# Retention's scores in pairs of head groups, its value products one group at a time, other load parts and new orders on every engine

### What is the reference?

```python
x = x + 0.5 * moe(layernorm(x))       # 15 experts, the top 3 weighted, and one shared expert
x = x + retention(layernorm(x))
x = x + 0.5 * moe(layernorm(x))
x = x + 0.5 * fp4_ffn(layernorm(x))   # blockwise FP4 rounding of x, h and the weights
x = x + differential_attention(layernorm(x))
x = x + 0.5 * fp4_ffn(layernorm(x))

# moe
scores = softmax(xt @ gate_w.T); topk_w, topk_idx = top_k(scores, 3)
comb = zeros((T, 15)).at[arange(T)[:, None], topk_idx].add(topk_w / sum(topk_w))
h = einsum('td,efd->etf', xt, fc1_w) + fc1_b
a = gelu(h[..., F:]) * h[..., :F] * geglu_mult
y = einsum('etd,te->td', einsum('etf,edf->etd', a, fc2_w) + fc2_b, comb)

# retention, 8 heads of 16
Q, K = xpos(X @ W_Q), xpos(X @ W_K, downscale=True); V = X @ W_V
scores = einsum('bhsd,bhtd->bhst', Q, K) * D     # D: powers of gamma, causal
Y = einsum('bhst,bhtv->bhsv', scores, V)
out = silu(X @ W_G) * (groupnorm(Y) * gn_weight + gn_bias) @ W_O
```

### Which lines change?

The loads: `fc1` in six parts rather than five, `fc2` in four rather than three; the constants split in `small` (loaded first, on ScalarE's queue) and `later`; the selection matrix is no longer loaded but made by ScalarE in three pieces from a 15-column table in `small`.

```diff
-FC1_PARTS = [(0, 2), (2, 5), (5, 9), (9, 13), (13, SLOTS)]
-FC2_PARTS = [(0, 5), (5, 11), (11, SLOTS)]
+FC1_PARTS = [(0, 2), (2, 4), (4, 7), (7, 11), (11, 14), (14, SLOTS)]
+FC2_PARTS = [(0, 4), (4, 8), (8, 12), (12, SLOTS)]
+SEL_PART = 5
...
-    def act_sel(self, act):
-        act.wait_ge(self.sel_in, 32)
-        act.activation(self.env.sel[:, :], self.sel[:, :], ACT.Copy).then_inc(self.sel_done, 1)
+    def act_sel(self, act, k):
+        a, b = SEL_PART * k, SEL_PART * (k + 1)
+        act.wait_ge(self.small_in, 16)
+        act.activation(self.env.sel[:, a:b, :],
+                       self.env.small[0:2 * E, SMALL["expert"]][:, a:b].unsqueeze(2).to_broadcast([2 * E, SEL_PART, P]),
+                       ACT.Copy).then_inc(self.sel_done, 1)
```

```diff
-    def pe_score(self, pe, c, g):
-        u = GROUPS * c + g
-        if g == 0:
+    def pe_score(self, pe, c, p):
+        if p == 0:
...
-        elif g > 1:
-            pe.wait_ge(self.masked, u - 1)
-        bank, rows = (self.a_bank, self.b_bank)[g % 2], slice(32 * g, 32 * (g + 1))
+        else:
+            pe.wait_ge(self.masked, GROUPS * c + 2)
         for t in range(CT):
             cols = slice(t * P, (t + 1) * P)
-            ins = pe.matmul(bank[:, t * CN:(t + 1) * CN].rearrange("p (k n) -> p k n", k=2),
-                            self.KT[rows, cols], self.Q2[rows, :, cols], start=True, stop=True)
-        ins.then_inc(self.scored, 1)
+            for g, bank in ((2 * p, self.a_bank), (2 * p + 1, self.b_bank)):
+                rows = slice(32 * g, 32 * (g + 1))
+                ins = pe.matmul(bank[:, t * CN:(t + 1) * CN].rearrange("p (k n) -> p k n", k=2),
+                                self.KT[rows, cols], self.Q2[rows, :, cols], start=True, stop=True)
+                if t == CT - 1:
+                    ins.then_inc(self.scored, 1)
```

The start and the late stages on TensorE:

```diff
-        self.pe_keep(pe, 7, 18)
+        self.pe_keep(pe, 7, 22)
         moe.pe_turn_x(pe, 0)
-        self.pe_keep(pe, 7, 2)
+        self.pe_keep(pe, 7, 3)
         moe.pe_gate_up(pe, 0, 0)
+        moe.pe_gate_up(pe, 0, 1)
         moe.pe_logits(pe, 0)
-        moe.pe_gate_up(pe, 0, 1)
-        self.pe_keep(pe, 7, 10)
+        self.pe_keep(pe, 7, 4)
+        moe.pe_down(pe, 0, 0)
+        moe.pe_gate_up(pe, 0, 2)
+        moe.pe_gate_up(pe, 0, 3)
+        moe.pe_down(pe, 0, 1)
+        self.pe_keep(pe, 7, 6)
         moe.pe_turn_comb(pe, 0)
...
-        self.pe_keep(pe, 4, 21)
+        self.pe_keep(pe, 4, 9)
         fp4.pe_turn_h(pe, 0)
         self.pe_keep(pe, 4, 3)
         fp4.pe_down(pe, 0)
-        fp4.pe_turn_h(pe, 1)
-        self.pe_keep(pe, 4, 3)
-        fp4.pe_down(pe, 1)
+        self.pe_keep(pe, 4, 14)
         diff.pe_turn_x(pe, 0)
...
-        self.pe_keep(pe, 4, 74)
+        self.pe_keep(pe, 4, 51)
         diff.pe_turn_a(pe, 0)
         self.pe_keep(pe, 4, 2)
         diff.pe_out(pe, 0)
-        self.pe_keep(pe, 4, 18)
+        self.pe_keep(pe, 4, 12)
         diff.pe_turn_a(pe, 1)
```

More of the change, by code:

```diff
@@ L41, with columns @@
 TIE_UP = 1.0 + 2.0 ** -22
-FC1_PARTS = [(0, 2), (2, 5), (5, 9), (9, 13), (13, SLOTS)]
-FC2_PARTS = [(0, 5), (5, 11), (11, SLOTS)]
[L48 to L53, removed]
+FC1_PARTS = [(0, 2), (2, 4), (4, 7), (7, 11), (11, 14), (14, SLOTS)]
+FC2_PARTS = [(0, 4), (4, 8), (8, 12), (12, SLOTS)]
+SEL_PART = 5
+def columns(*widths):
+    at, out = 0, {}
+    for name, n in widths:
+        out[name] = slice(at, at + n)
+        at += n
+    return out
+SMALL = columns(("ident", P), ("gateT", E), ("b1", 2 * SLOTS), ("mult", SLOTS), ("sfc2b", 1), ("expert", E))
+LATER = columns(("even", 2), ("ln", 2), ("lam", 4 * SD), ("gn", 2 * P))
 def wait(eng, sem, value):
@@ L464, in pe_gate_up @@
                 pe.wait_ge(self.lo_done, c + 1)
[L465 to L470, removed]
+            for k, (a, b) in enumerate(FC1_PARTS):
+                if (c == 0 and a <= i < b) or (c == 1 and a == i):
+                    pe.wait_ge(load.fc1_lo, k + 1)
         for half, out in ((1, bank[:, 0:CN]), (0, bank[:, CN:])):
@@ L482, in pe_weights @@
             pe.wait_ge(self.comb_done, c + 1)
-            if c == 0:
-                pe.wait_ge(self.load.sel_done, 1)
+        if c == 0:
+            pe.wait_ge(self.load.sel_done, min(e + 1, E - 1) // SEL_PART + 1)
         wait(pe, self.a_done, E * c + e)
         for k in range(min(2, E - e)):
-            ins = pe.matmul(self.w_bank[:, k * CN:(k + 1) * CN], self.env.sel[:, (e + k) * P:(e + k + 1) * P],
+            ins = pe.matmul(self.w_bank[:, k * CN:(k + 1) * CN], self.env.sel[:, e + k, :],
                             self.comb2[:, c % 2, :], start=True, stop=True)
@@ L1491, in pe_program @@
         moe.pe_down(pe, 0, 15)
+        moe.pe_turn_comb(pe, 1)
+        moe.pe_gate_up(pe, 1, 0)
         moe.pe_gate_up(pe, 1, 1)
@@ L1500, in pe_program @@
         moe.pe_gate_up(pe, 1, 4)
-        moe.pe_down(pe, 1, 2)
-        moe.pe_weights(pe, 1, 2)
         ret.pe_turn(pe, 0)
         moe.pe_gate_up(pe, 1, 5)
-        ret.pe_values(pe, 0)
-        moe.pe_gate_up(pe, 1, 6)
         ret.pe_project(pe, 0, 0)
         ret.pe_project(pe, 0, 1)
+        ret.pe_values(pe, 0)
+        moe.pe_weights(pe, 1, 2)
+        moe.pe_down(pe, 1, 2)
+        moe.pe_down(pe, 1, 3)
+        ret.pe_turn_qk(pe, 0)
+        moe.pe_gate_up(pe, 1, 6)
+        ret.pe_state(pe, 0)
@@ L1509, in pe_program @@
         moe.pe_gate_up(pe, 1, 7)
+        ret.pe_score(pe, 0, 0)
         moe.pe_weights(pe, 1, 4)
-        moe.pe_down(pe, 1, 3)
         moe.pe_down(pe, 1, 4)
         moe.pe_down(pe, 1, 5)
+        ret.pe_value(pe, 0, 0)
+        ret.pe_score(pe, 0, 1)
+        ret.pe_value(pe, 0, 1)
         moe.pe_gate_up(pe, 1, 8)
-        ret.pe_turn_qk(pe, 0)
+        ret.pe_value(pe, 0, 2)
+        moe.pe_weights(pe, 1, 6)
+        moe.pe_gate_up(pe, 1, 9)
+        ret.pe_value(pe, 0, 3)
+        moe.pe_weights(pe, 1, 8)
@@ L1516, in pe_program @@
+        moe.pe_gate_up(pe, 1, 10)
+        moe.pe_gate_up(pe, 1, 11)
+        moe.pe_gate_up(pe, 1, 12)
         moe.pe_down(pe, 1, 6)
         moe.pe_down(pe, 1, 7)
[L1518 to L1528, removed]
@@ L1577, in pe_program @@
[L1577 to L1583, removed]
+        moe.pe_gate_up(pe, 2, 5)
+        ret.pe_turn(pe, 1)
+        moe.pe_gate_up(pe, 2, 6)
+        moe.pe_weights(pe, 2, 2)
+        ret.pe_project(pe, 1, 0)
+        ret.pe_values(pe, 1)
+        ret.pe_project(pe, 1, 1)
+        moe.pe_weights(pe, 2, 4)
+        moe.pe_gate_up(pe, 2, 7)
@@ L1594, in pe_program @@
-        moe.pe_weights(pe, 2, 8)
-        ret.pe_out(pe, 1)
-        moe.pe_gate_up(pe, 2, 13)
+        ret.pe_score(pe, 1, 1)
+        ret.pe_value(pe, 1, 0)
+        moe.pe_gate_up(pe, 2, 12)
+        moe.pe_down(pe, 2, 4)
+        ret.pe_value(pe, 1, 1)
+        moe.pe_down(pe, 2, 5)
+        moe.pe_gate_up(pe, 2, 13)
+        ret.pe_value(pe, 1, 2)
+        moe.pe_weights(pe, 2, 8)
+        moe.pe_gate_up(pe, 2, 14)
+        ret.pe_value(pe, 1, 3)
+        moe.pe_down(pe, 2, 6)
         moe.pe_down(pe, 2, 7)
@@ L1599, in pe_program @@
         moe.pe_down(pe, 2, 9)
+        self.pe_keep(pe, 4, 1)
+        moe.pe_weights(pe, 2, 10)
+        moe.pe_gate_up(pe, 2, 15)
+        moe.pe_weights(pe, 2, 12)
+        moe.pe_gate_up(pe, 2, 16)
         moe.pe_down(pe, 2, 10)
+        ret.pe_turn_z(pe, 1)
         moe.pe_down(pe, 2, 11)
-        moe.pe_weights(pe, 2, 10)
-        moe.pe_turn_x(pe, 3)
[L1604 to L1608, removed]
+        moe.pe_down(pe, 2, 12)
@@ L1609, in pe_program @@
+        ret.pe_out(pe, 1)
+        moe.pe_weights(pe, 2, 14)
+        moe.pe_down(pe, 2, 13)
+        fp4w.pe_turn_gate_up(pe)
+        fp4w.pe_turn_down(pe)
+        moe.pe_down(pe, 2, 14)
+        moe.pe_down(pe, 2, 15)
+        moe.pe_down(pe, 2, 16)
+        moe.pe_turn_x(pe, 3)
+        moe.pe_turn_y(pe, 2)
+        moe.pe_logits(pe, 3)
         moe.pe_gate_up(pe, 3, 0)
-        moe.pe_weights(pe, 2, 12)
-        moe.pe_logits(pe, 3)
         moe.pe_gate_up(pe, 3, 1)
         moe.pe_gate_up(pe, 3, 2)
-        moe.pe_down(pe, 2, 14)
@@ L1640, in pe_program @@
+        moe.pe_down(pe, 3, 7)
         moe.pe_gate_up(pe, 3, 10)
+        moe.pe_down(pe, 3, 8)
+        moe.pe_weights(pe, 3, 8)
+        moe.pe_down(pe, 3, 9)
         moe.pe_gate_up(pe, 3, 11)
-        moe.pe_down(pe, 3, 7)
-        moe.pe_down(pe, 3, 8)
+        moe.pe_down(pe, 3, 10)
+        moe.pe_gate_up(pe, 3, 12)
         fp4.pe_turn_x(pe, 0)
-        moe.pe_gate_up(pe, 3, 12)
-        moe.pe_weights(pe, 3, 8)
         moe.pe_gate_up(pe, 3, 13)
-        moe.pe_down(pe, 3, 9)
+        moe.pe_weights(pe, 3, 10)
@@ L1686, in pe_program @@
         diff.pe_values(pe, 0)
-        self.pe_keep(pe, 4, 4)
+        fp4.pe_turn_h(pe, 1)
+        self.pe_keep(pe, 4, 3)
+        fp4.pe_down(pe, 1)
+        self.pe_keep(pe, 4, 24)
         diff.pe_turn_x(pe, 1)
@@ L1801, in act_program @@
         moe.act_gelu(act, 2, 5)
+        ret.act_xt(act, 1)
         moe.act_gelu(act, 2, 6)
-        ret.act_square(act, 1)
```

(54 more changed lines are left out.)

439 lines of the change are left out of this document (203 added, 236 removed).

### Where does the old version spend its time?

One profiled execution on the slowest core, in us unless ns is written; L12 is line 12 of the kernel. 1 busy time (PEld: TensorE's weight loads), 2 busy tenths in 40 slices (PEclk: granted clock), 3 DMA queues, 4 the chain that ended last, 5 costly groups with the idle time before them and its releaser, 6 DMA issues.

```text
span 245.9 us, 3383 instructions; the slowest of 8 cores (236.9 to 245.9 us)
## 1 busy us (share of the span) xinstructions
PE 228.6 (93%) x1171; PEld 161.5 (66%) x1171; DVE 170.5 (69%) x452; ACT 95.3 (39%) x186; POOL 35.1 (14%) x37
## 2 busy tenths in 40 slices
PE   8949999999999995999999999998989999689995
PEld 3527888877889863788988878773456543443453
DVE  1672878896513546655476869649987999878980
ACT  2486373447102114581234753434233503136221
POOL 1436201316004002220401010001002000011000
PEclk9986999999955586799799999999999999799999
DMA  6998000000000000000000000000000000000000
GB/s 108 273 326 267 15 0 0 1 3 0 4 0 0 0 0 0 0 3 0 4 0 0 0 4 0 1 3 0 0 0 0 3 0 0 0 1 3 0 21 21
DMA packets 3642, 6.52 MB, mean 27 GB/s; under 512 B 366, under 2 KB 2188, under 8 KB 3626
## 3 DMA queue, kind: packets, MB, share of 16 engines
q1 hardware_dynamic: 3626, 6.31, 9.0%
HBM read 6.05 MB, written 0.26 MB: 26 GB/s over the span
## 4 chain that ended last, share of the span: by engine, by line
PE 63%; DVE 24%; ACT 4%; issue 4%; DMA 2%; POOL 1%; SPq 1%; ACTq 0%; DVEq 0%; POOLq 0%
PE bank L537 14%; PE bank L74 8%; PE bank L75 7%; PE bank L76 7%; PE bank L487 6%; PE bank L762 4%; PE bank L735 3%; DMA X<-in_x 2%; PE bank L639 2%; PE bank L1161 2%; DVE diff_products L1278 2%; PE bank L474 2%; DVE diff_products L1324 1%; DVE fp_h_v L869 1%; DVE diff_scores L1286 1%
## 5 line engine op out<-in xcount | busy, mean ns | idle before, releaser
L495 ACT ACTIVATE moe_gelu<-bank,small 128x256 f32<-128x256 f32 x68 | 31.8, 473 | 62.5 <-PE bank L76 60.4
L1432 PE MATMUL bank<-ones 128*128 128x512 bf16 x220 | 54.3, 394 | 1.1 <-DVE moe_chosen L349 1.1
L74 PE MATMUL bank<-moe_xh,fc1h 128*128 128x256 f32 x126 | 45.8, 363 | 0.2 <-DVE moe_gated L508 0.2
L537 PE MATMUL bank<-moe_act,fc 128*128 128x256 f32 x136 | 41.5, 417 | 0.0
L508 DVE SCALAR_TENSOR_TENSOR moe_gated<-bank,small,moe_gelu 128x256 f32<-128x256 f32 x60 | 28.4, 479 | 16.5 <-ACT moe_gelu L495 16.3
L516 DVE SCALAR_TENSOR_TENSOR moe_act<-bank,small,moe_gated 128x256 f32<-128x256 f32 x60 | 28.1, 480 | 16.7 <-PE bank L487 9.0
L1432 PEld LDWEIGHTS bank<-ones 128*128 128x128 bf16 x220 | 22.2, 101 | 25.4 <-issue 4.4
L76 PE MATMUL bank<-moe_xl,fc1h 128*128 128x256 f32 x126 | 38.0, 301 | 0.0
L75 PE MATMUL bank<-moe_xh,fc1l 128*128 128x256 f32 x126 | 38.0, 301 | 0.0
L74 PEld LDWEIGHTS bank<-moe_xh,fc1h 128*128 128x128 f32 x126 | 26.5, 210 | 4.9 <-issue 1.7
L75 PEld LDWEIGHTS bank<-moe_xh,fc1l 128*128 128x128 f32 x126 | 26.5, 210 | 1.5 <-issue 0.8
(11 more groups left out here) (211 smaller groups left out, 315.5 us busy)
## 6 DMA issues: line engine op xcount, KB each, us to landing
load_fc<-in_fc1T SPq DMA_DIRECT2D x3, 512.0 KB, 11.2
fc<-in_fc2T SPq DMA_DIRECT2D x2, 384.0 KB, 11.8
ret_rope<-in_rope SPq DMA_DIRECT2D x1, 512.0 KB, 10.0
load_fc<-in_fc1T SPq DMA_DIRECT2D x1, 384.0 KB, 7.8
ret_attn_w<-in_attnW SPq DMA_DIRECT2D x1, 384.0 KB, 13.8
fp4w_gate_up<-in_wgu SPq DMA_DIRECT2D x1, 384.0 KB, 10.2
fc<-in_fc2T SPq DMA_DIRECT2D x1, 320.0 KB, 9.6
X<-in_x SPq DMA_DIRECT2D x2, 128.0 KB, 4.2
```

Source lines behind the costliest of these rows:

```text
L74: pe.matmul(out, w_hi, x_hi, start=start, stop=False)
L495: act.activation(self.GS[:, g % self.GATES, :], self.gx_bank[g % 2][:, 0:CN], ACT.Gelu, bias=self.env.b1[:, i, 1:2]).then_inc(self.gelu_do ...
L537: pe.matmul(y, env.fc2[:, i * P:(i + 1) * P], self.A[:, g % self.ACTS, :], start=(i == 0), stop=(i == SLOTS - 1)).then_inc(self.y_step, 1)
L1432: pe.matmul(self.env.banks[bank][:, 0:4 * P].rearrange("p (k n) -> p k n", k=4), ones, ones.unsqueeze(1).to_broadcast([P, 4, P]), start=Tr ...
```

### How fast was the old version?

| | |
|---|---|
| Time, median of 3 | 246.35 us (244.1, 246.35, 259.83) |
| The profiled execution's own time | 247.66 us |
| Its span on the slowest core (0) | 245.9 us |
| Spans of the 8 cores | 236.9 to 245.9 us |
| PE busy | 228.6 us (93%), x1171, of which 54.3 us are the 220 products on ones |
| DVE, ACT, POOL busy | 170.5 (69%), 95.3 (39%), 35.1 us (14%) |
| Chain that ended last | PE 63%, DVE 24%, ACT 4%, issue 4%, DMA 2% |
| Loaded and stored | 6.52 MB, nearly all within the first 25 us |

### Faster or slower?

The edit saved 3.2% of the run time.

The changed kernel takes 238.1 us (four runs, 238.07 to 238.13) against 246.08 us; the ratio is 0.9681, interval 0.9597 to 0.9766.

The account below looks back on a forecast made before the run. The prediction took TensorE and its clock to bound the first two thirds, VectorE the late stages. It summed 246.35 - 4 - 3 - 1.5 = 237.9, say 238 us, 8 times in 10 within 231 to 246.

Parts of the forecast that it names:

- The clock behind the block of value products: Retention: after 24 narrow instructions TensorE runs at clock 0.51 for 16.40 us, losing 8 us; 4 us taken as gain.
- The discount for cores that keep their clock: Retention: only 4 of the 8 us lost were counted, because cores differ and only the slowest sets the end.
- puts each group's value products between full-width expert products: Retention: the new placing of the value products was to win back clock, 4 us taken of 8 us lost.
- The turn from the first to the third layer without its gap: Between expert layers: TensorE idles 3.0 of 13.00 us; turning the input while expert products remain gains 3 us.
- The start: Kernel start: TensorE idles 3.3 of 8.00 us; experts not waiting behind routing and no selection matrix load gain 1.5 us.
- The late stages: Kernel end: VectorE busy 44.81 of 50.00 us, its work stays; staggered batch halves give 0.5 us either way, counted as nothing.
- The rival: Split narrow products still lower the clock elsewhere, new late semaphore waits: 252 us; slower by over 2% given 0.10.
- the three forecast terms: Gains subtracted from the old time: 4 us at the value products, 3 us at the turn, 1.5 us at the start.

### Why the time came out as forecast, and which steps did not hold

The main cause of the 8 us is TensorE's clock at the retention stage. The value products there (scores times V) have 16 output columns each; 1.2 us after they began the clock of the old kernel's slowest core fell to 0.50, that is to 1.2 instead of 2.4 GHz, and stayed there for 20.5 us without any idle time. In the changed kernel such a stretch lasts 6.8 us on the slowest core: half of the difference, some 6.8 us, is what this is worth by estimate. By the same estimate another 3.4 us of clock came back at the turn to the third layer, where the old kernel had 6.8 us at half clock, and 1.7 us at retention of the second sequence. From the end of the first sequence's first expert layer to the end of the second sequence's last, TensorE's busy time on the slowest core fell from 114.50 to 103.39 us for the same 627 recorded instructions, while its idle time rose from 3.00 to 4.71 us. That the width of the products is what brings the clock down is shown by one edit: with only the value products made 128 columns wide, in the old order, the kernel took 236.9 us, 0.9619 of the old time (0.9584 to 0.9655), and the stretch was gone on every core. (The values summed change with that edit too; no run separates the two.) Why the changed kernel's cores, which all still fall, recover sooner is not settled beyond this: with the old order of the expert steps 16 of 21 fallen cores came back only between 81 and 89 us, wherever retention's steps stood; with the new order all 24 were back by 75.1 us.

Step by step:

- The total, 238 us, and its range of 231 to 246 us held: 238.1 us was measured. That it fits to 0.1 us is luck: the terms it was added up from missed one by one, in both directions.
- The clock behind the block of value products (a stretch at half clock behind a block of 24 narrow instructions; forecast 4 of up to 8 us): the narrow products do lower the clock, but the size was too small. The stretch was 20.5 us, not 16.4, since it began 1.2 us after the start of the block and not behind its end. The slowest core got back some 6.8 us here by estimate; with the clock won elsewhere its busy time in the expert layers fell by 11.1 us, against 1.7 us more idle time. The discount for cores that keep their clock was the mistake: the slowest core sets the time, and in most runs there was one that lost it for long. The old kernel's runs show slowest cores at 241 to 246 us and others of the same runs at 234 to 239 us.
- The change "puts each group's value products between full-width expert products", so that they no longer lower the clock: this step failed. In the changed list two of the first sequence's four groups have only a score step between them, and on all eight cores of the changed kernel the clock still falls at this place, for 3.4 to 6.8 us. What the change does is to let it come back sooner. The split alone, in the old order, took 248.8 us (1.0118, interval 1.0065 to 1.0172), slower; with the scores paired as well 246.4 us, no gain. Only together with the new order of the expert steps around them does it pay: there, going back to blocks cost 4.1 us (242.2 us). Which of the surrounding steps lets a fallen core recover in 6.8 us or less rather than in up to 20.5 us is not settled.
- The turn from the first to the third layer without its gap (forecast 3 us, all of it idle time): for the first sequence the idle time at this place fell from 2.96 to 1.25 us, but the new lists gave the second sequence's turn a gap of 2.07 us that the old ones did not have, so the idle time of the expert layers as a whole grew. What this step did win on the slowest core is clock: the 6.8 us at half clock there went, some 3.4 us. With wide value products on both, every core lost its clock there for 3.4 to 6.8 us with the old lists and none with the new. With the first sequence's turn put behind the second sequence's last expert products in the new kernel the time was 245.5 us, 7.4 us more, since 3.5 of 23 us were idle and the clock there was 0.78; the old lists filled their late turn with retention's projections, so that is not the price of the old order. The forecast had no term for the clock behind this gap.
- The start (forecast 1.5 us): this missed on the slowest core. It reached the end of the first chunk at 48.7 us against 47.4 us before. From 12 to 20 us TensorE was busy for 6.60 us instead of 4.70 us, at a clock of 1.00 instead of 0.75, but from 20 to 30 us it ran at 0.50. On a core of the changed kernel that kept the clock it was 44.2 us, so the gain is there and the clock takes it on the slowest.
- The late stages, counted as nothing (the two sequences' steps further apart; bound by VectorE): they gave 1.5 us between the slowest cores, 81.0 to 79.5 us, of which TensorE's idle time was 1.2 us. No run put them back alone.
- The rival, that narrow products apart would lower the clock elsewhere and cost time, came true in part: the split in the old order did cost 1.2%, with one new wait of 1.4 us on its slowest core; but the clock fell on five of eight cores only.

With wide products on both, old and new lists stood at 0.9619 and 0.9591 (0.949 to 0.9692) of the old time. So nothing beyond the clock was shown to be won by the new orders and loads, and the three forecast terms summed to the right number with the wrong shares: on the slowest cores the expert layers and retention behind the first chunk gave 9.4 us where 7 were forecast, the start took 1.3 us where 1.5 were to be won, and the end gave 1.5 us where nothing was forecast. The new load parts and the made selection matrix were not tried alone.

On the gate itself, the Trainium skill ("TensorE: Matmul & The Clock Gate", Part 1: The HAM clock gate) says that the default is the half rate and that activity releases it, with the two levels 1.2 and 2.4 GHz. The two levels agree with the rows here (0.50 and 1.00). In its section "HAM oscillation" the clock falls over idle gaps between groups of matmuls; the late turn (3.5 us idle, clock 0.78) agrees with that in kind, with a longest single wait of 1.4 us. But the old kernel's 20.5 us at 0.50 with 20.50 us busy do not come from idle time, and there the measurement decides.

### What carries over to other kernels?

Lay the granted clock beside the busy time in every stretch, on the slowest core and on a fast one: a TensorE that is 100% busy at 0.5 is a loss that no wait shows. Where narrow matmuls stand at the start of such a stretch, first try wider ones, even with columns that nobody needs (into space that may be overwritten, or masked operands). Here, on 128 columns instead of 16, they cost next to nothing and took the kernel in its old order to 0.9619 (0.9584 to 0.9655), against 0.9681 (0.9597 to 0.9766) for this whole reordering; a version with the right sums was not tried. An order that works does so as a whole: retention's part of it, tried alone in three forms, gave 1.2% more time, nothing, and about 1% less, with spreads that overlap.

### What did the runs show of the hardware?

Eight times the columns were almost free: in float32, 8 recorded value products of 16 columns took 0.80 us and 8 of 128 columns 0.89 us at the full clock. The weight load of each (128 by 128) took some 190 ns in both, longer than the 100 and 111 ns from one product to the next, so loads overlap. The Trainium skill ("TensorE: Matmul & The Clock Gate", Back-to-back issue gap) says that the spacing in a stream of loads and matmuls is set by both; the rows agree in so far as the columns alone do not set it.

The same list on eight cores of one chip gives unlike cores, 236.4 and 246.3 us on one die in one execution of the kernel with the value products split between expert products in the old order, by whether the clock falls at the first sequence's value products. A core that has fallen can stay at half clock through 20.5 us of unbroken work.

In the old kernel the time of the fall went with how long it lasted: the three cores that fell between 66.6 and 67.2 us stayed down for 20.5 us, the five that fell between 69.0 and 70.2 us for 3.4 to 13.7 us.
